# Order of the row scores and their maxima in a two-head attention pipeline on one core

## The edit

In every step but the first, TensorE does head 1's row scores ahead of the queries of g+3 and head 0's row scores right behind them, ahead of the transposed scores; before, head 1's came behind the queries and head 0's behind the transposed scores. VectorE takes both maxima ahead of the low part of the queries, where before the low part stood between them. No instruction is added or removed and no wait is changed.

```diff
 VectorE:
-                    if looks_3 and not opening:
-                        queries_low(p + (b + 3) // B, (b + 3) % B)
                     if looks_2 and not opening:
                         maxima(p2, b2, 0, 1)
+                    if looks_3 and not opening:
+                        queries_low(p + (b + 3) // B, (b + 3) % B)
 TensorE:
                     if looks_1:
                         turn_maxima(p1, b1)
+                    if looks_2 and not opening:
+                        scores(p2, b2, 1)
                     if not opening and (is_at_most(p, NP - 2) or b + 3 < B):
                         wait(pe, qlo_set, g + 3)
                         queries(p + (b + 3) // B, (b + 3) % B)
                     if looks_2 and not opening:
-                        scores(p2, b2, 1)
+                        scores(p2, b2, 0)
                     if p == NP - 1 and b == B - 1:
                         turn_context(0, 4, NP)
                     if not (p == 0 and b == 1):
                         scores_t(p, b)
...
-                    if looks_2:
+                    if opening:
                         scores(p2, b2, 0)
-                    if opening:
                         pe.wait_ge(klo_set, B)
```

More of the change, by code:

```diff
@@ L644, in step @@
                         maxima(0, 2, 1, 1)
+                    if looks_2 and not opening:
+                        maxima(p2, b2, 0, 1)
                     if looks_3 and not opening:
                         queries_low(p + (b + 3) // B, (b + 3) % B)
-                    if looks_2 and not opening:
-                        maxima(p2, b2, 0, 1)
                     if b == 0 and p >= 1:
```

## What the kernel has to compute

```python
q_hk  = (layernorm(x) @ Wq.T).reshape(b, s, H, K)
q_big = einsum('bshk,hkq->bshq', q_hk, w_kc_q)
kv    = kv_c * cos + rotate_half(kv_c) * sin
q_r   = einsum('bshq,hqr->bhsr', q_big, W_qr)
k_r   = einsum('bld,hdr->bhlr', kv, W_kr)
scores = einsum('bhsr,bhlr->bhsl', q_r, k_r)
attn   = softmax(scores, axis=-1)
ctx_c  = einsum('bhsl,bld->bhsd', attn, kv)
out    = einsum('bhsd,hkd->bshk', ctx_c, w_kc_kv).reshape(b, s, H * K) @ Wo.T
x = x + tanh(g_xattn) * out
x = x + tanh(g_ffn) * (layernorm(x) @ (w * scale).T + bias)
```

## Where the time went without the edit

| what | value |
|---|---|
| time, median of three runs | 185.85 us |
| time of the profiled execution | 185.07 us |
| its span | 183.2 us |
| PE (TensorE) busy | 168.4 us (92%) |
| VectorE busy | 136.4 us (74%) |
| ScalarE busy | 124.9 us (68%) |
| GpSimd busy | 79.0 us (43%) |
| granted TensorE clock | full in all 40 slices |
| chain that ended last | PE 72%, DVE 15%, DMA 6%, ACT 3% |

### One profiled run, no edit

One profiled execution on the slowest core, in us unless ns is written; L12 is line 12 of the kernel. 1 busy time (PEld: TensorE's weight loads), 2 busy tenths in 40 slices (PEclk: granted clock), 3 DMA queues, 4 the chain that ended last, 5 costly groups with the idle time before them and its releaser, 6 DMA issues.

```text
span 183.2 us, 4653 instructions
## 1 busy us (share of the span) xinstructions
PE 168.4 (92%) x1768; PEld 147.8 (81%) x1768; DVE 136.4 (74%) x313; ACT 124.9 (68%) x241; POOL 79.0 (43%) x50
## 2 busy tenths in 40 slices
PE   0889995999999999999999999988999999999993
PEld 0667864898898988988988889877768999999992
DVE  3766876878787788778877878777765487777863
ACT  3358886787888788888888788879798633333410
POOL 0062001766545664566446654675466411111220
PEclk9999999999999999999999999999999999999999
DMA  5995322424433432541542421312210001000003
GB/s 158 342 263 188 86 47 51 116 77 115 109 103 90 122 94 65 124 134 30 147 106 83 115 54 36 101 35 48 52 63 4 0 0 32 29 31 30 2 0 115
DMA packets 10133, 15.56 MB, mean 85 GB/s; under 512 B 1536, under 2 KB 4864, under 8 KB 10112
## 3 DMA queue, kind: packets, MB, share of 16 engines
q1 hardware_dynamic: 10112, 15.28, 30.0%
HBM read 9.96 MB, written 1.05 MB: 60 GB/s over the span
## 4 chain that ended last, share of the span: by engine, by line
PE 72%; DVE 15%; DMA 6%; ACT 3%; issue 2%; SPq 0%; DVEq 0%
PE ps_t L721 20%; PE ps_a L721 20%; PE ps_c L721 15%; PE ps_s L721 9%; DVE mx L560 8%; DMA f1w<-w_f_dram 6%; DVE q_hl L553 5%; PE ps_s L809 3%; PE ps_t L835 2%; PE ps_s L835 2%; PE ps_t L970 1%; DVE y L700 1%; ACT L435 1%; ACT p_f L398 1%; ACT xn L380 1%
## 5 line engine op out<-in xcount | busy, mean ns | idle before, releaser
L321 POOL TENSOR_TENSOR p_lo<-p_f,p_hi 128x1024 f16<-128x1024 f32 x32 | 68.5, 2141 | 51.9 <-ACT p_hi L418 44.7
L560 DVE TENSOR_REDUCE mx<-ps_s 128x2 f32<-128x512 f32 x64 | 44.0, 691 | 15.4 <-PE ps_s L721 14.4
L398 ACT ACTIVATE p_f<-ps_t 128x1024 f32<-128x1024 f32 x32 | 32.7, 1022 | 11.1 <-PE ps_t L721 11.1
L418 ACT ACTIVATE p_hi<-ps_t 128x1024 f16<-128x1024 f32 x32 | 32.8, 1024 | 0.0
L356 ACT ACTIVATE q_hl<-ps_a 64x256 fp32r<-64x256 f32 x64 | 24.2, 379 | 8.6 <-PE ps_a L721 8.3
L553 DVE TENSOR_TENSOR q_hl<-ps_a,q_hl 64x256 fp32r<-64x256 f32 x64 | 27.0, 422 | 3.2 <-ACT q_hl L356 1.7
L721 PEld LDWEIGHTS ps_c<-v_hi,p_hi 128*128 128x128 f16 x256 | 23.7, 98 | 6.2 <-issue 3.7
L721 PE MATMUL ps_c<-v_hi,p_hi 128*128 128x65 f16 x256 | 26.9, 196 | 0.1
L721 PE MATMUL ps_c<-v_lo,p_hi 128*128 128x64 f16 x256 | 26.7, 193 | 0.0
L721 PE MATMUL ps_c<-v_hi,p_lo 128*128 128x65 f16 x256 | 26.7, 193 | 0.0
L721 PE MATMUL ps_s<-k_hi,q_hl 128*128 128x256 f32 x128 | 25.5, 283 | 0.3 <-DVE m_lo L506 0.3
(11 more groups left out here) (121 smaller groups left out, 361.0 us busy)
## 6 DMA issues: line engine op xcount, KB each, us to landing
q_hm<-q_hl SPq DMA_DIRECT2D x32, 128.0 KB, 2.3
wo<-w_o_dram SPq DMA_DIRECT2D x8, 320.0 KB, 2.9
f1w<-w_f_dram SPq DMA_DIRECT2D x8, 288.0 KB, 3.0
wq<-w_q_dram SPq DMA_DIRECT2D x8, 256.0 KB, 2.8
out_dram<-y SPq DMA_DIRECT2D x8, 128.0 KB, 1.8
kvr<-kv_rope_dram SPq DMA_DIRECT2D x1, 640.0 KB, 6.2
x_sb<-x_rows_dram SPq DMA_DIRECT2D x2, 256.0 KB, 3.7
wkr<-w_kr_dram SPq DMA_DIRECT2D x8, 64.0 KB, 2.1
```

The lines of the kernel that those rows point to most:

```text
L321: nc.gpsimd.tensor_tensor(p_lo[:, b].rearrange("p j h s -> p (j h s)"), p_f32[:, b % 2, :], p_hi[:, b].rearrange("p j h s -> p (j h s)"), ...
L398: nc.scalar.activation(p_f32[:, b % 2, :], scores_t, ACT.Exp)
L418: nc.scalar.activation(p_hi[:, b].rearrange("p j h s -> p (j h s)"), scores_t, ACT.Exp).then_inc(phi_set, 1)
L560: nc.vector.tensor_reduce(mx[:, b, 2 * h:2 * h + 2], ps_s[:, h, :].rearrange("p (c l) -> p c l", c=SC), AX_X, ALU.max).then_inc(max_set, 1)
```

## A guess before measuring

A loop over ScalarE's copy of the turned maxima and head 0's scores was to bound the step: 18 x 0.20 + 5 x 0.14 = 4.3 us, less 0.2, on 185.85 gives about 189.9 us, range 187.5 to 191.5.

## On the chip

New time over old: 1.0264, so slower.

The kernel after takes 190.71 us (median, 190.11 to 191.89). The ratio to the kernel before is 1.0264, with a 95% interval of 1.0217 to 1.0312: slower. The profiled execution has a span of 188.5 us, 5.3 us more than before. All ratios compare runs at nearly the full granted clock; the few at a lower one (such as 197.26 us at 0.965, with head 0's scores moved alone) stand outside them.

What follows compares the result with a forecast made beforehand.

Steps and rivals of the forecast that it cites:

- The loop: First exponential through ScalarE's copy of the turned maxima and head 0's scores to the next exponential: 2.34 + 0.05 + 1.49 = 3.88 us.
- The saved wait: TensorE's 0.17 us idle before turning the maxima, waiting for VectorE's last maximum, goes away: at most 0.2 us a step.
- The step with the smaller fold matrix: Step where ScalarE copies the smaller fold matrix: copy ends 2.40 us in, step 3.94 us against 3.80; five such, 0.14 each.
- The steps without a fold: Three steps after the 23 longer periods, with no fold copy: about 3.6 us each, giving back 0.2 us.
- The sum: Whole kernel: 18 x 0.20 + 5 x 0.14 = 4.3 us, less 0.2, so 185.85 + 4.1, about 189.9 us.
- The rivals: Follow-up alternatives: head 1's scores delay the queries, or VectorE's later low halves cost the time; no chance given.
- The way to the other side: ScalarE's copy comes early enough, 28 steps save 0.17 us each, about 181 us; faster by over 1% had chance 0.07.

## Afterwards

### Why the prediction was right

The forecast was 189.9 us, in a range of 187.5 to 191.5; measured are 190.71 us. The loop that makes the step longer was forecast, and it is what the runs show. Three smaller terms of the sum were off, and so was the reading of the wait that the change was to save.

**The main cause.** The change puts head 0's row scores ahead of the transposed scores. These scores may start only once ScalarE has copied the turned maxima out of the bank that they share, and ScalarE makes that copy behind both exponentials. That closes a loop: copy, head 0's scores, transposed scores, first exponential, fold's copy, second exponential, copy. It is 3.91 us long where a step took 3.68 us before. The kernel went from 185.85 to 190.71 us. With that one move alone the mean step was 3.92 us and the time 192.01 us, and with the whole change and only ScalarE's copy moved ahead of the second exponential the kernel took 182.11 us, a ratio of 0.9815 to the kernel before.

**The saved wait.** The prediction had TensorE's 0.17 us wait for VectorE's last maximum go away, worth at most 0.2 us in each step. The trace of the kernel before shows that wait in one step of four, ahead of the turn (0.17 us at 84.09). The weight loads of the turn in the steps on either side have no idle time marked:

```profile
80.44 0.08 PEld L809 LDWEIGHTS ps_s<-idents,mx 128*4 128x4 f32 x1
...
87.77 0.09 PEld L809 LDWEIGHTS ps_s<-idents,mx 128*4 128x4 f32 x1
```

They start 0.05 to 0.07 us behind VectorE's last maximum all the same, so little could be saved there. In the three steps without a fold the wait is 0.6 us (121.11, 124.78 and 128.44). In the full change the saving is hidden under the longer loop. It shows where the loop is opened by moving ScalarE's copy ahead of the second exponential: the mean step is then 3.62 us against 3.71 before, with TensorE's own work as the chain. So it is worth 0.09 us in the mean of these steps and not 0.17, and very unevenly: the step with the wait of 0.17 us went from 3.68 to 3.39 us, its neighbours from 3.68 and 3.67 to 3.64, the one with the smaller fold matrix from 3.80 to 3.79, and those without a fold from 3.67 or 3.68 to between 3.22 and 3.37.

**The loop.** It was forecast as 2.34 us from the first exponential to the copy's end, 0.05 for the signal and 1.49 to the next exponential, 3.88 us. Measured in the kernel after are 2.34, 0.11 and 1.46 us. The term that was mis-sized is the signal from ScalarE to TensorE. It had been put at the 0.05 us that VectorE's signal to TensorE takes. With the shorter third term the loop comes to 3.91 us, 0.03 more than forecast. The steps themselves, with one of the larger fold matrices, are 3.91 to 3.97 us, save one of 4.07 us whose extra was not traced. TensorE was to idle some 0.3 us ahead of head 0's scores: measured is an idle time of 0.47, 0.23 and 0.22 us ahead of them (87.84, 91.75 and 83.91) and none that the profile marks in the step with the smaller fold matrix (79.96).

**The step with the smaller fold matrix.** Forecast at 3.94 us, it is 3.83 to 3.85 us. The forecast had kept the 2.40 us that the old order takes from the first exponential's start to the end of the copy of the turned maxima. There the fold's copy began 1.08 us after the exponential (90.03 and 91.11). After the change the fold's matmuls stand directly behind the transposed scores, the fold's copy starts 0.92 us after the exponential (77.61 and 78.53), and the way is 2.23 us (to 79.84).

**The steps without a fold.** The three of pair 6 were to be about 3.6 us and to give back 0.2 us in all, and did not. The two plain ones are 3.67 and 3.66 us, the same as before. The other one holds a copy of 0.72 us for the linear layer on ScalarE, ahead of the copy of the turned maxima. The forecast overlooked it. Before, it fell into idle time (3.67 us for that step); now it is in the loop (4.28 us). That is 0.6 us lost.

**The sum.** It was +4.1 us. The two profiled executions differ by 5.3 us and the medians by 4.9, so the forecast change was too small, by 0.8 us of the medians. By the traces the 18 steps with a larger fold matrix cost 4.7 us (forecast 3.6), the five with the smaller one 0.2 us (0.7), the three without a fold 0.6 us (-0.2), and the last pair gave back some 0.15 us.

**The rivals.** Head 1's scores moved ahead of the queries alone, in the kernel before, cost 1.2 us, a ratio of 1.0067, through a different wait (VectorE's maximum ahead of the turn). VectorE's order put back, with the rest of the change kept, left the time at 191.1 us. Neither makes the main part of the loss.

**The way to the other side.** The prediction named it: if ScalarE's copy came early enough, about 181 us. It does not come early enough in the changed kernel. With the copy moved ahead of the second exponential it took 182.11 us. The copy's move is not a gain for itself: in the kernel before, it gave 190.89 us, a ratio of 1.0272, because there the turn comes late and ScalarE idles 0.55 us for it ahead of the second exponential.

**The bank.** The Trainium skill, page "PSUM — Partial Sum Buffer", section "PSUM bank collisions raise a hardware error", says that a write of TensorE and a read of ScalarE that overlap in time raise an error when they touch one bank and the same 32 partitions of it, even at different columns. No run here shows that; the kernel orders the two by the wait on `mxt_set`. Giving the turned maxima a bank of their own would by this account open the loop without moving ScalarE's copy. It was not tried: the kernel's buffers hold all eight banks (four for the transposed scores, two for the row scores, one each for the queries and the values product).

### What to carry to other kernels

Before a producer is moved ahead in a software pipeline, follow the wait that frees its output buffer, and add up the loop that it closes: if the freeing instruction stands behind consumers of what the producer now delays, that loop is the new step, however full or idle the engines look. Instructions on an engine in such a loop have no slack left, so every rarely run one on it (a copy made once) must be counted too. A reorder on one engine may pay only together with the matching reorder on another: here the new order of TensorE and VectorE alone cost 2.6%, ScalarE's early copy alone 2.7%, and both together gained 1.9%.

### What the runs showed of the hardware beyond expectation

The time from ScalarE's reported end to the start of a waiting weight load on TensorE was 0.11 to 0.12 us, in the kernel after (87.73 to 87.84) and in that with head 0's scores moved alone (82.60 to 82.72), while VectorE's was 0.05 us (84.04 to 84.09 in the kernel before). In the kernel after it is 0.11 or 0.12 us for 23 of the 24 copies between 36 and 128 us. Whether the engine, the kind of instruction or the number of waits makes the difference was not tested: head 0's scores wait for two signals, the turn for one.
